# VectorE's late pieces in front of the weighted product of an expert unit, at even places only

**Profile.** The page is one execution under the profiler, slowest core; times in us unless marked ns, Lnnn a source line. Parts: engine busy times, 40 slices in busy tenths (PEclk is TensorE's granted clock), DMA queues, the critical chain, the costliest instruction groups (busy, mean ns, idle before and its releaser), DMA issues.

```text
span 340.4 us, 6309 instructions
## 1 busy us (share of the span) xinstructions
PE 308.3 (91%) x1884; PEld 223.3 (66%) x1884; DVE 283.3 (83%) x562; ACT 215.4 (63%) x403; POOL 206.6 (61%) x295
## 2 busy tenths in 40 slices
PE   1786998989999999989999999999999989999973
PEld 1655775777767776766766767766767646776731
DVE  6689787888888888888738799998799999999981
ACT  4635877887878788876665745554665833463531
POOL 2175557474746758478690477648966735757670
PEclk9969999999999999999999999999999997999995
DMA  6910000200000000000000411011224213122200
GB/s 174 323 63 3 5 2 5 65 2 4 4 2 5 2 2 2 1 4 3 4 2 0 125 66 62 34 62 62 62 66 92 62 35 92 33 77 78 94 0 31
DMA packets 9435, 15.39 MB, mean 45 GB/s; under 512 B 3096, under 2 KB 3616, under 8 KB 9280
## 3 DMA queue, kind: packets, MB, share of 16 engines
q1 hardware_dynamic: 9264, 14.80, 14.4%
q10 hardware_dynamic: 144, 0.26, 0.3%
HBM read 13.67 MB, written 1.12 MB: 43 GB/s over the span
## 4 chain that ended last, share of the span: by engine, by line
PE 49%; DVE 25%; issue 10%; POOL 8%; ACT 4%; DMA 2%; SPq 1%; POOLq 1%; ACTq 0%; DVEq 0%
PE bank L1251 8%; PE bank L1223 8%; PE bank L1157 6%; PE bank L1159 6%; PE bank L1158 6%; PE bank L1235 5%; DVE M L877 5%; PE bank L1434 4%; DVE F L1081 3%; DVE F L1089 3%; DVE F L1129 3%; POOL F L539 2%; POOL F L548 2%; DMA xs<-in_x 2%; DVE F L1092 1%
## 5 line engine op out<-in xcount | busy, mean ns | idle before, releaser
L877 DVE TENSOR_REDUCE M<-bank 128x2 f32<-128x512 f32 x128 | 85.8, 683 | 19.9 <-PE bank L1223 19.2
L627 ACT ACTIVATE F<-bank 128x512 f32<-128x512 f32 x128 | 73.6, 599 | 10.5 <-PE bank L1235 8.8
L548 POOL TENSOR_TENSOR F<-F 128x512 f32<-128x512 f32 x35 | 46.1, 1316 | 55.1 <-DVE F L1129 41.6
L1223 PE MATMUL bank<-Kx,Qst 128*128 128x512 f32 x128 | 59.8, 469 | 6.7 <-DVE M L877 6.4
L743 ACT ACTIVATE F<-bank,b 128x512 f32<-128x512 f32 x36 | 24.8, 689 | 52.9 <-PE bank L1159 52.9
L1235 PE MATMUL bank<-Qst,Kx 128*128 128x256 f32 x256 | 51.9, 285 | 0.0
L1235 PEld LDWEIGHTS bank<-Qst,Kx 128*128 128x128 f32 x256 | 46.9, 189 | 5.7 <-ACT F L627 0.6
L539 POOL TENSOR_TENSOR F<-F,cwB 128x512 f32<-128x512 f32 x32 | 46.9, 1466 | 0.0
L458 POOL TENSOR_SCALAR Kx<-stage,cols 128x256 fp32r<-128x256 f32 x96 | 45.3, 491 | 0.0
L455 POOL TENSOR_TENSOR Qst<-stage,zcol 128x256 fp32r<-128x256 f32 x24 | 14.7, 614 | 44.3 <-DVE stage L860 44.3
L1434 PE MATMUL bank<-F,w 128*128 128x512 f32 x72 | 38.7, 621 | 3.1 <-DVE F L1148 1.8
(11 more groups left out here) (144 smaller groups left out, 626.0 us busy)
## 6 DMA issues: line engine op xcount, KB each, us to landing
cwB<-cw_scratch SPq DMA_DIRECT2D x32, 256.0 KB, 3.1
F<-in_w SPq DMA_DIRECT2D x1, 2304.0 KB, 9.9
Qst<-mhl SPq DMA_DIRECT2D x64, 4.0 KB
out_y<-ga_b SPq DMA_DIRECT2D x4, 256.0 KB, 3.4
xs<-in_x SPq DMA_DIRECT2D x3, 256.0 KB, 5.3
w<-in_w SPq DMA_DIRECT2D x1, 576.0 KB, 10.8
ga_b<-ga_scratch SPq DMA_DIRECT2D x1, 512.0 KB, 4.8
xs<-in_x ACTq DMA_DIRECT2D x1, 256.0 KB, 3.9
```

The costliest lines, as they stand in the source:

```text
L548: pool.tensor_tensor(av[r], X[r], sg[r], ALU.mult).then_inc(a_ready, 1)
L627: act.activation(pt[i % PE_RING], bank[ST_BANK + i % 2][:], ACT.Exp, scale=SCALE)\
L877: dve.tensor_reduce(out=M[:, par, i % 2, 2 * (i // 2):2 * (i // 2) + 2], in_=bank[S_BANK + i % 2][:].rearrange("p (a k) -> p a k", a=2), a ...
L1223: pe.matmul(bank[S_BANK + i % 2][:], Qst[par][:, g, qt * P:(qt + 1) * P], Kx[:, par, 2 * pair:2 * pair + 2, :].rearrange("p a b -> p (a b) ...
```

**Old kernel.**

- time, median of 3 runs: 341.45 us (341.22 to 344.01)
- profiled execution, own time: 342.21 us
- its span: 340.4 us
- mean granted clock of TensorE: 0.974 of full
- busy: TensorE, VectorE, ScalarE, GpSimd: 308.3, 283.3, 215.4, 206.6 us

**Reference program.**

```python
logits = xt @ gate_w.T
scores = softmax(logits);  biased = scores + gate_b
idx = top_k(biased, 2)[1]
cw = sum(one_hot(idx, 8) * scores[idx], axis=1)
h1 = einsum('td,efd->etf', xt, w1) + b1
h3 = einsum('td,efd->etf', xt, w3) + b3
p = h1 * h3                                   # even columns g, odd columns l
a = min(g, 7) * sigmoid(1.702 * min(g, 7)) * (clip(l, -7, 7) + 1)
routed = einsum('te,etd->td', cw, a @ w2.T + b2)
y = routed + shared expert;  x = x + gb * y
```

**Modification.** Inside a unit, the pieces of an even place (2k) stood behind the weighted product of the unit before; now they stand in front of it, right behind the clamp of `pg`. The pieces that stood at an odd place on VectorE, behind the clamp of `pl`, are moved to the even place that follows, behind the next unit's `pg` and its clamp: the residual (13 to 14), the statistics (9 and 15 to 10 and 16), the variance (17 to 18), the logits (39 to 40), the two top choices (43 and 45 to 44 and 46) and the expert weights (47 to 48). The low half of H2 (38) and the scores (42) keep their numbers and only change sides with the weighted product. The division at 3 stays at its odd place, and the pieces of TensorE, ScalarE and GpSimd keep their numbers.

```diff
-    OUT_BY, RES_BY, ST2_BY, VARC_BY, NEWTON_BY, XN2_BY = 13, 13, (9, 15), 17, (11, 12, 13), 30
-    X2T_BY, H2_BY, H2L_BY, GATE_BY, LOG_BY, GEXP_BY = 33, (35, 36), 38, 39, 39, 41
-    SCORE_BY, TOP_BY, WEIGHT_BY = 42, (43, 45), 47
+    OUT_BY, RES_BY, ST2_BY, VARC_BY, NEWTON_BY, XN2_BY = 13, 14, (10, 16), 18, (11, 12, 13), 30
+    X2T_BY, H2_BY, H2L_BY, GATE_BY, LOG_BY, GEXP_BY = 33, (35, 36), 38, 39, 40, 41
+    SCORE_BY, TOP_BY, WEIGHT_BY = 42, (44, 46), 48
...
                     dve.wait_ge(pg_ready, k + 1)
                     dve.tensor_scalar(pg[r], pg[r], LIMIT, None, ALU.min).then_inc(gm_ready, 1)
+                    beside(2 * k)
                     if n > 0 or c > 0:
                         weighted(c, n - 1) if n > 0 else weighted(c - 1, NX - 1)
-                    beside(2 * k)
                     dve.wait_ge(t1l_ready, k + 1)
```

**Predicted.** It took TensorE and the VectorE-GpSimd loop to keep nearly the same pace; VectorE 0.8 to 1.3 us ahead and TensorE's smaller losses, less its new wait, made about 1.7 us: 339.7 us, range 336.8 to 342.6.

**Outcome.** Run time stayed within half a per cent, down by 0.35%.

| | before | after |
|---|---|---|
| time, median of 17 runs | 341.67 us (340.0 to 344.4) | 340.46 us (338.83 to 342.23) |
| ratio to before | | 0.9965, 95% interval 0.995 to 0.998 |
| profiled execution, own time | 342.21 us | 339.74 us |
| its span | 340.4 us | 338.0 us |
| mean granted clock of TensorE | 0.974 | 0.978 |

The kernel became faster by about 1.2 us. The two traces stand further apart, 2.4 us of span, because executions of one kernel differ: among the 17 of the changed kernel the granted clock ran from 0.967 (342.23 us) to 0.983 (338.83 us). So the traces are read for what happens in a stretch, and the ratio for its worth.

The account below looks back on a forecast made before the run.

Parts of the forecast that it names:

- The held operations: VectorE's routing pieces of 1.07, 1.21, 1.27, 0.65 us take 0.19 in front of the weighted product, saving about 3.4 us.
- The routing units: VectorE-GpSimd loop: units of 6.7, 5.8 and 4.8 us against 3.66 without a piece, 6.3 extra; 2.2 gained.
- The pieces that had been hidden: Statistics and logits pieces, hidden before the change, would now cost about 0.6 us in the VectorE-GpSimd loop.
- The residual and the variance: On VectorE, the residual's add (1.05 us) and the variance step (0.84) would save perhaps 1.3 us more.
- The late exponential: Logits some 1.5 us later make ScalarE's exponential, with its table load of 1.28, push the next unit back about 0.8.
- TensorE: Expert stage: loses most of 2.5 us idle and 2 us at the lower clock, then waits for the last routing weights.
- The sum: VectorE 0.8 to 1.3 us ahead; TensorE released earlier but waiting for the last routing weights; about 1.7 us counted.

**Why the prediction was right, and where its terms missed.**

The main cause of the gain: the pieces of the last chunk's routing ran on VectorE while GpSimd worked, and those with two inputs in SBUF that fell beside one of its operations were held until it ended. In front of the weighted product GpSimd has nothing to do, and they run at their own length. With the pieces of the routing alone moved, the kernel took 340.71 us against 341.98 of the kernel before (ratio 0.996, 0.994 to 0.998), as with the whole change (0.9965); with the residual, statistics and variance alone, 0.9992 (0.9974 to 1.001).

- **The held operations.** They were priced at 0.19 us each once GpSimd rests, instead of 1.07, 1.21, 1.27 and 0.65. Measured after the change: 0.19, 0.19, 0.18 and 0.18. A hold is not confined to two inputs: the first step of the variance, with one, took 0.84 us beside GpSimd's product, until 221.09 where that ended at 221.07, and 0.17 after the change. That the rest of GpSimd matters, and not the order of the piece against the next unit's product, was shown with the same pieces at the same places but behind the weighted product: two other small operations went from 0.19 to 1.28 and 1.19, and the kernel took 345.86 us, ratio 1.0089. The Trainium skill, "SBUF — State Buffer", section "Who interferes with whom", says that a VectorE instruction with two SBUF inputs contends with a GpSimd instruction that reads SBUF, that the port pair they share is an exclusive lock, and that the order of issue decides who blocks. By that rule the trace agrees: the reciprocal L993 with its one input took 0.18 while GpSimd worked (270.20 to 271.49), and the product L994 behind it, with two, lasted until 271.53, 0.04 us after GpSimd's operation had ended.
- **The routing units.** They were to fall from 6.3 us of extra time to about 4.1. Between the weighted products of units 20 and 23 the time fell from 17.32 to 14.10 us, but the scores had moved into the unit ahead, which grew from 3.66 to 4.52. Together that is 3.22 - 0.86 = 2.4 us gained where 2.2 had been counted.
- **The pieces that had been hidden: too small.** About 0.6 us of loss was counted for statistics and logits. The statistics alone cost 0.63, as their two units went from 3.76 and 3.75 us to 4.07 each. The low half of H2, which had no number of its own, and the logits cost 0.5 together: the two units that hold them went from 3.35 and 4.10 us to 3.95 and 4.00.
- **The residual and the variance: too large.** They were to save 1.3 us, and as VectorE's own time they did (1.05 to 0.42 and 0.84 to 0.17). But in front of the weighted product they stand in the loop, and their units shrank only by 0.32 and 0.42 us. With the statistics' loss, the whole gain up to the product of unit 17 is 0.2 us.
- **The late exponential: a miss.** It was to push the next unit back by 0.8 us, with the table load of 1.28 behind the logits. The load started at 263.85, ahead of the wait for the logits; ScalarE then waited 0.53, and VectorE's next unit came without a gap. This term measured nothing.
- **TensorE: a miss in the size.** It was to lose most of its 2.5 us of idle time and 2 us at the lower clock. The lower clock did go (1.00 instead of 0.76 and 0.82), but the idle time was only exchanged: 0.86 us for a product of VectorE (`pl`) and 1.35 for the last routing weights, which the prediction had named as a wait without a number. Nor was the clock worth 2 us at the end: from the weighted product of unit 24 on, both traces take nearly the same, 41.02 and 40.87 us. For most of that stretch VectorE and GpSimd set the pace, 3.68 us a unit; where VectorE did wait for what comes out of TensorE, it waited as long in both (1.1 and 1.0 us). The gain of the trace, 2.2 us between the first and the last weighted product, is made in the loop of VectorE and GpSimd: 1.85 of it lies between the products of units 17 and 24.
- **The sum.** It said 1.7 us; the median of 17 runs fell by 1.2, and the ratio's interval allows 0.7 to 1.7. That the total is nearer than its terms is partly luck: the loss of 0.8 to the exponential that did not come and the 0.4 to 0.9 credited to TensorE that did not come either are of opposite sign. VectorE was put 0.8 to 1.3 us ahead; the losses and gains named for its loop, 2.2 - 0.6 - 0.8, give the 0.8, and which term makes the 1.3 is not said. The traces show 2.2 us of gain in the loop, more than the medians do: the profiled execution before was 0.5 us above its median and the one after 0.7 below. How much of the 2.2 a typical execution gains stays open.

With the transposition of the last routing weights two half-steps later TensorE's wait of 1.35 us went, and from unit 24 to 35 the kernel was 0.55 us quicker than with the change alone; a part of what the pieces saved had been given back there.

**What to carry to other kernels.**

Look at the small operations that take far longer than their shape does elsewhere in the same trace, and at what GpSimd does until the moment they end. Put such pieces where GpSimd waits for VectorE, directly in front of the operation that releases it; directly behind that operation was the worst of the three places seen here. A piece that is not held where it stands may lose by the move: each of the two statistics pieces made its unit 0.3 us longer. Moving only the held pieces was not tried. Then ask which engine waits for the results of the pieces, for that wait is where the gain can be lost again.

**What the runs showed of the hardware.**

- Several held operations in a row are each held by a GpSimd operation of its own: with the pieces behind the weighted product, 1.28 us until the gate product ended and 1.19 us until the expert product ended, back to back.
- ScalarE's table load ran ahead of the wait of the activation that needs it: 263.85 to 265.13, while the logits came only at 265.6; the activation followed 0.53 us after the load.
- After one wait of 1.91 us TensorE's granted clock was a mix of its two levels (0.76 in that stretch); with the waits of 0.86 and 1.35 us and six matmuls between them it stayed at 2.4 GHz. With the pieces behind the weighted product a wait of 2.15 us left it at 2.4 GHz in the stretch behind (1.00), and after the next wait, of 2.17 us, it was at 1.2 GHz for a whole stretch of 4 us (0.50). So the length of a single wait does not tell whether the clock falls.
